# Where two pieces of VectorE and GpSimd work stand at the change from attention to MLP

### What does this kernel compute?

```python
        y = attn.transpose(0, 2, 1, 3).reshape(b, n, c) @ Wproj.T + bproj
        x = x + y
        h2 = layer_norm(x, norm2_g, norm2_b)
        m = jax.nn.gelu(h2 @ W1.T + b1, approximate=False) @ W2.T + b2
        return x + m
```

### What does the change do?

The first part of the scales covers five images instead of six and is formed at the end of attention's step 6 instead of step 7; the second part covers three images instead of two. GpSimd adds the bias and the result to the last image's tiles behind the norm of MLP's fourth chunk instead of behind the second.

```diff
-        SCALED_FIRST = (BATCH - 2) * BT
+        SCALED_FIRST = (BATCH - 3) * BT
...
             def pool_program(pool, between):
+                def add_down(old):
+                    w(pool, "u_ready", old + 1)
+                    own = tok[:, old * BT:(old + 1) * BT, :]
+                    pool.tensor_tensor(own, own, bdown_row[:, :].rearrange("p (a c) -> p a c", a=1).to_broadcast([P, BT, P]),
+                                       ALU.add).then_inc(S["down_added"], 1)
+
+                def add_result(old):
+                    emptied(pool, "Y1", old)
+                    w(pool, "down_added", old + 1)
+                    own = tok[:, old * BT:(old + 1) * BT, :]
+                    pool.tensor_tensor(own, own, res[:, old * BT:(old + 1) * BT, :], ALU.add).then_inc(added, 1)
...
                     if old is not None and n < BATCH - 1:
-                        add_down()
+                        add_down(old)
                     if n == BATCH:
                         between()
...
-                    if old is not None:
-                        if n >= BATCH - 1:
-                            add_down()
-                        add_result()
+                    if old is not None and n < BATCH:
+                        if n == BATCH - 1:
+                            add_down(old)
+                        add_result(old)
                 for n in range(-1, BATCH + 1):
                     step(n, at_step(n))
+
+                def last_additions():
+                    add_down(BATCH - 1)
+                    add_result(BATCH - 1)
+                return last_additions
...
                         add(1)
-                        if n == BATCH - 1:
+                        if n == BATCH - 2:
                             scales_of_first()
                         stats(1)
...
-                    att_pool(pool, lambda: norms(0, 2))
+                    last_additions = att_pool(pool, lambda: norms(0, 2))
                     for m in range(2, AHEAD):
                         norms(m, m + 1)
+                        if m == 3:
+                            last_additions()
                         for g in W_STEPS[m - 2] if m - 2 in W_STEPS else []:
                             weights_low(g)
```

More of the change, by code:

```diff
@@ L1014, in q_out @@
                         pool.tensor_tensor(q4, q4, r.to_broadcast([P, 2, HEADS - 1, HD]), ALU.mult).then_inc(S["qs_ready"], 1)
[L1016 to L1026, removed]
                     if now is not None:
```

### Where does the old version spend its time?

One profiled execution on the slowest core, in us unless ns is written; L12 is line 12 of the kernel. 1 busy time (PEld: TensorE's weight loads), 2 busy tenths in 40 slices (PEclk: granted clock), 3 DMA queues, 4 the chain that ended last, 5 costly groups with the idle time before them and its releaser, 6 DMA issues.

```text
span 809.3 us, 19777 instructions
## 1 busy us (share of the span) xinstructions
PE 733.9 (91%) x5201; PEld 626.1 (77%) x5201; DVE 586.9 (73%) x1935; ACT 468.7 (58%) x1254; POOL 429.7 (53%) x486
## 2 busy tenths in 40 slices
PE   3999999378999999977999999999999999999992
PEld 1343333167999999966889889999899989999992
DVE  3698988766888888738678776646446646688886
ACT  4445443157777777545655566676665545666661
POOL 1111211025366667674477776777777754466663
PEclk9999999879999999989999999999999999999997
DMA  7221120020000000000211114323333322456664
GB/s 201 98 69 52 52 78 0 28 112 1 2 1 2 2 2 1 2 0 1 82 55 54 54 51 101 92 81 84 85 83 94 101 70 68 119 152 176 174 190 136
DMA packets 55973, 56.80 MB, mean 70 GB/s; under 512 B 10148, under 2 KB 47556, under 8 KB 55492
## 3 DMA queue, kind: packets, MB, share of 16 engines
q1 hardware_dynamic: 46304, 37.83, 16.9%
q0 software_dynamic: 8448, 17.45, 6.4%
q10 hardware_dynamic: 1124, 0.34, 0.2%
HBM read 32.90 MB, written 22.69 MB: 69 GB/s over the span
## 4 chain that ended last, share of the span: by engine, by line
PE 59%; DVE 10%; ACT 4%; issue 4%; DMA 1%; POOL 1%; DVEq 0%; SPq 0%; POOLq 0%; ACTq 0%
PE bank L1489 10%; PE bank L1461 5%; PE bank L1474 5%; PE bank L1463 5%; PE bank L1462 5%; PE bank L757 3%; PE bank L1799 3%; PE bank L791 2%; PE bank L1446 2%; PE bank L1755 2%; PE bank L820 2%; PE bank L822 2%; PE bank L821 2%; PE bank L798 2%; PE bank L763 1%
## 5 line engine op out<-in xcount | busy, mean ns | idle before, releaser
L1392 POOL DMA_INDIRECT mixed<-yt,sidx x136 | 131.4, 966 | 84.6 <-ACT yt L1547 49.1
L1489 PE MATMUL bank<-w2T,hmt 128*128 (+1 forms) x816 | 114.0, 276 | 0.0
L570 DVE TENSOR_TENSOR res<-bank,norm 128x512 f32<-128x512 f32 x144 | 91.5, 683 | 16.3 <-PE bank L370 13.2
L1489 PEld LDWEIGHTS bank<-w2T,hmt 128*128 128x128 f32 (+1 forms) x816 | 102.3, 192 | 0.1
L1566 DVE TENSOR_TENSOR hm<-bank,sl 128x342 f32<-128x342 f32 x136 | 69.8, 513 | 37.2 <-ACT sl L1514 33.8
L1560 DVE TENSOR_TENSOR xl<-bank,xh 128x128 fp32r<-128x128 f32 x136 | 39.4, 290 | 66.2 <-ACT xh L1509 64.6
L464 POOL TENSOR_TENSOR redu<-redu_full,redu 32x512 fp32r<-32x512 f32 x16 | 20.5, 1280 | 110.0 <-ACT redu L436 110.0
L1243 POOL DMA_INDIRECT xs<-hx,didx x64 | 62.2, 971 | 24.8 <-issue 18.6
L1514 ACT ACTIVATE sl<-bank 128x342 f32<-128x342 f32 x136 | 62.2, 457 | 16.4 <-PE bank L1463 5.9
L370 PEld LDWEIGHTS bank<-redu,w_taps 128*128 128x128 f32 x144 | 26.3, 194 | 57.8 <-DVE res L570 35.9
L370 PE MATMUL bank<-redu,w_taps 128*128 128x512 f32 x144 | 66.4, 508 | 4.4 <-DVE res L570 3.4
(11 more groups left out here) (283 smaller groups left out, 2054.9 us busy)
## 6 DMA issues: line engine op xcount, KB each, us to landing
xg<-xs SPq DMA_DIRECT2D x136, 65.0 KB
res<-mixed SPq DMA_DIRECT2D x14, 512.0 KB, 4.2
xcm<-in_x_by_channel SPq DMA_DIRECT2D x8, 512.0 KB, 5.0
tok<-in_x SPq DMA_DIRECT2D x8, 512.0 KB, 4.1
out<-tok SPq DMA_DIRECT2D x14, 256.0 KB
mixed<-yt,sidx POOLq DMA_INDIRECT x136
w2T<-in_L_ffn_w SPq DMA_DIRECT2D x1, 1536.0 KB, 6.5
raw<-in_L_ffn_w SPq DMA_DIRECT2D x1, 1368.0 KB, 6.1
```

The lines of the kernel that those rows point to most:

```text
L570: dve.tensor_tensor(prod[t].rearrange("p (h w) -> p h w", w=SIDE), tapb[g % TB][:, :].rearrange("p (h w) -> p h w", w=SIDE), norm[s][:, 16 ...
L1392: pool.indirect_dma_start(mixed, bass.IndirectOffsetOnAxis(sidx[n % RY][:, :], 0), yt[n % RY][:, :], None).then_inc(scattered[n % RS], 16)
L1489: ins = pe.matmul(y_bank(n)[:, 0:P], hmt[n % 2][0:m, k, :], w2T[0:m, c], start=(k == 0), stop=(k == len(HT) - 1))
```

### What were the times without the change?

| | |
|---|---|
| time, median of 3 runs | 814.73 us (812.42 to 814.87) |
| profiled execution, its time and its span | 811.03 us, 809.3 us |
| TensorE busy (share of the span) | 733.9 us (91%) |
| VectorE busy | 586.9 us (73%) |
| ScalarE busy | 468.7 us (58%) |
| GpSimd busy | 429.7 us (53%) |
| share of the chain that ended last | PE 59%, DVE 10%, ACT 4%, issue 4%, DMA 1%, POOL 1% |
| TensorE busy and granted clock, 320 to 340 us | 19.06 us, 1.00 |
| TensorE busy and granted clock, 340 to 360 us | 16.95 us, 0.83 |

### What happened to the run time?

New time over old: 1.0076, so slower.

The changed kernel takes 819.52 us (median of 5 runs, 818.19 to 820.77) against 813.6 us before (median of 5, 809.91 to 814.87). The ratio is 1.0076, with a 95% interval of 1.005 to 1.0103: 0.76%, or 6.2 us, slower (the two medians differ by 5.9 us).

What follows compares the result with a forecast made beforehand. TensorE was taken to bound attention, VectorE close behind, then a four-engine chain MLP's start. Terms: 3.5 + 1.2 + 2.0 - 1.3 - 2.6 = 2.8 us later, taken as about 2: 816.6 us, range 812.6 to 820.2.

Steps and rivals of the forecast that it cites:

- the chain ahead of the scores reaches TensorE through the banks: Attention's step 7: last image's scores start about 4.4 us late, and some 3.5 us reach TensorE and attention's end.
- the half clock behind that idle time: Attention's end: TensorE idle of about 3.5 us may halve its clock, 2.7 us more at about even odds, counted as 1.2.
- the additions beside the second scale chain: Ahead of MLP's fifth chunk: VectorE's SBUF operations stall beside GpSimd's two moved additions, 2.0 us later.
- no wait for the norm at MLP's start: MLP's start: with scales ready early, TensorE's 1.18 us idle for GpSimd's first norm goes, 1.3 us gained in all.
- full clock through MLP's start: MLP's start, 340 to 360 us: granted clock of 0.83 before; if it stays full, an estimated 2.6 us gained.
- What bounds the stretch: Up to about 344 us TensorE bounds attention, VectorE close behind; then a chain over four engines bounds MLP's start.
- The discount for the median: Whole kernel: median before lies at the upper end of its runs, so 2.8 us later is taken as about 2.
- the two clock terms: Half clock at attention's end, counted as 1.2 us later, and full clock over MLP's start, 2.6 us gained.

### Why was the prediction right in direction and too small in size?

**The main cause.** The changed kernel is slower by 0.76%, 6.2 us. In the traces the greater part, 4.0 of the 6.3 us by which MLP's fifth chunk comes late, is from the scale chain in its new place. Put ahead of the last image's scores, 6.3 us of VectorE work delayed the banks that TensorE needed in attention's step 7; TensorE lost 3.7 us there in three short waits and their restarts, and 2.9 us more while its clock was then at half. Attention ended 6.6 us late, and MLP's start gave 2.7 us of it back. With the chain moved alone the kernel was 0.41% slower. GpSimd's two additions in their new place held up VectorE's second scale chain and cost 2.3 us in the changed kernel; moved alone they made the kernel before 0.33% slower. The intervals of these two ratios (0.19 to 0.62% and 0.17 to 0.48%) overlap, so which costs more is read from the traces alone.

The sum of the prediction, term by term, up to the fifth chunk's first up product, each from the trace of the kernel after unless another run is named:

| step of the prediction | predicted | measured |
|---|---|---|
| the chain ahead of the scores reaches TensorE through the banks | +3.5 | +3.7 |
| the half clock behind that idle time | +1.2 (2.7 at even odds) | +2.9 |
| the additions beside the second scale chain | +2.0 | +2.3 (3.0 when moved alone) |
| no wait for the norm at MLP's start | -1.3 | -1.4 |
| full clock through MLP's start | -2.6 | -1.2 |
| sum | +2.8 | +6.3 |

**What bounds the stretch: right.** The prediction held that TensorE bounds attention with VectorE close behind. The last image's first scores on VectorE came 4.3 us late, 4.4 predicted, and TensorE's output product 3.7 us, 3.5 predicted, so there was less than 1 us of slack to swallow it. With a chain 1.4 us shorter TensorE's output product came 1.2 us earlier, so the path was tight nearly one for one.

**The clock in attention's tail: right as a mechanism, taken at half its price.** The prediction held that TensorE's idle time may bring the half clock, gave about even odds to a loss of 2.7 us, and counted 1.2 (half would be 1.35). The clock fell in the changed kernel and, by the same 2.9 us, with the chain moved alone. With the changed kernel's idle time filled by repeated matmuls the granted clock stayed at 1.00 and attention ended 2.9 us earlier. So the fall hung on TensorE's own waiting, as far as one execution of each kernel shows.

**The clock at MLP's start: the step that failed.** The prediction took 2.6 us for a clock that stays full once the norm's wait of 1.18 us is gone. The wait went, and the clock fell all the same, only later and for a shorter stretch: 1.2 us were saved. The first up product still waited 1.84 us for the turn's way through ScalarE and VectorE. With the first scale chain left out of the kernel before, the start saved a similar 1.0 us of clock, and that kernel is faster by just 0.22% (0.04 to 0.39%). The price itself was nearly right, though: with six links less in the moved chain the clock stayed full through MLP's start, and 2.4 us were saved there. The same wait, 1.84 to 1.86 us, stood in all seven traces, and the clock fell at MLP's start in six. So it alone does not decide whether the clock falls, and what does stays open. The failed step is the condition, that taking away the norm's wait keeps the clock up.

**The additions: right in mechanism, slightly small.** GpSimd ran two additions and two low weight parts back to back, 8.1 us, and three links of the second scale chain lasted 2.24, 1.57 and 1.56 us beside them, where before two had lasted 1.61 and 1.53 us and the others about 0.2. The chain grew by 2.4 us. The Trainium skill's page "SBUF — State Buffer", section "SBUF: two separate sides", calls the port pair that GpSimd shares with VectorE an exclusive lock, held for a whole instruction, which a VectorE operation with two SBUF inputs or in a two-port mode has to wait for when GpSimd's operation came first. By that rule the trace agrees: links between SBUF tiles waited out GpSimd's additions and low parts, and an operation that reads a bank did not. These are the two rows of the kernel before, VectorE's low part and GpSimd's first addition:

```profile
346.98 0.68 DVE L2142 TENSOR_TENSOR mhl<-bank,mhh 128x512 fp32r<-128x512 f32 x1
```

```profile
346.82 2.38 POOL L1019 TENSOR_TENSOR tok<-tok,bdown_row 128x1024 f32<-128x1024 f32 x1
```

Beside GpSimd's one-input operations, which read SBUF too, the trace does not agree with it: in the kernel after, links with two inputs passed at 0.20 us each while GpSimd formed `u`. These are GpSimd's row and one of the links:

```profile
325.19 3.75 POOL L1013 TENSOR_SCALAR u<-tok,sc_a,sc_b 128x128 f32<-128x128 f32 x8
```

```profile
327.88 0.20 DVE L126 TENSOR_TENSOR rhalf<-rhalf,rvar 128x40 f32<-128x40 f32 x1
```

**The discount for the median: right.** From its sum of 2.8 us the prediction took off another 0.8, as the median before, 814.73 us, lay high in its runs. Later medians of the kernel before were 813.6, 813.5 and 813.2 us.

The forecast of 816.6 us fell 2.9 us short of the measured 819.52. The sum was short by 3.5 us, 1.7 and 1.4 of them in the two clock terms, which fell to the same side. The time lies in the stated range of 812.6 to 820.2, near its upper end; slower by over 0.3% had been given a chance of 0.42, and within 0.3%, which did not come, 0.46.

What stays open is how much of the clock's loss in attention's tail comes back in MLP anyhow. With the idle time filled, attention ended 2.9 us earlier and the whole kernel was 0.2% faster than the changed one, with overlapping intervals.

### What carries over to other kernels?

Work that costs little at the end of a stage can cost more ahead of it: the scale chain cost a wait of 1.2 us in its old place and 6.6 us of attention's time in its new one. Before moving such work earlier, look for a place on the same engine with that much idle time, and follow what waits behind it, through the banks it has yet to free. A wait taken from TensorE at one point can be worth less than its neighbourhood at half clock suggests, as the clock may fall behind the next wait (1.2 us saved of 2.6 expected, though 2.4 in another run), while short waits that a change adds can cost nearly as much again in clock as in idle time (2.9 us beside 3.7). Small dependent operations between SBUF tiles want to be away from long GpSimd operations on SBUF, since each link can last as long as one of these.

### What did the runs show of the hardware?

Three waits of 1.08, 1.01 and 0.94 us with short work between them were enough to bring TensorE from 2.4 to 1.2 GHz, and the half clock then lasted through about 6 us of dense matmuls. With the shorter chain two waits of 1.01 and 0.94 us were enough, and it lasted about 3.5 us. Single waits of 1.56 us in MLP's second and third steps of the kernel before, with full work around them, did not bring it. A wait of 1.84 us ahead of the first up product was followed by the half clock in the changed kernel and not with the shorter chain, so the length of a single wait does not tell by itself.

The same work can also meet another clock in another trace. MLP's first routing table step, nearly 80 us behind the change's last effect, has the same waits in both traces. Its router and down products before:

```profile
459.58 1.92 PE L1755 MATMUL bank<-routerT,hc 128*128 128x8 f32 x16 [0.37 <-issue]
461.36 3.82 PE L1799 MATMUL bank<-downT,mgv 128*128 128x128 f32 x32
```

and after:

```profile
466.11 2.92 PE L1760 MATMUL bank<-routerT,hc 128*128 128x8 f32 x16 [0.37 <-issue]
468.89 6.07 PE L1804 MATMUL bank<-downT,mgv 128*128 128x128 f32 x32
```

They took 5.6 us before and 8.9 us after, at half clock for a good part. The experiments had this fall too (the granted clock between 460 and 480 us was 0.83 in the run of the additions alone, 0.91 in that of the chain alone, and 0.96 without the first chain). It moved this stretch by 3.3 us between two traces that show no cause for it. The runs of the kernel before that were timed beside the experiments, 39 in all, bear on it: the five fastest (808.4 to 810.9 us) have a mean granted clock of 0.970 to 0.974, the eight slowest (814.5 to 815.4 us) 0.965 to 0.968. So the spread of one kernel's times goes with its clock; what sets the clock from run to run was not tested. The Trainium skill's page "TensorE: Matmul & The Clock Gate", section "Part 1: The HAM clock gate (the "warmup" mystery)", says of a kernel's start that the number of slow matmuls differs from run to run of the same kernel. The rows above are of two kernels and from the middle, so they show something like it and do not test it.
